# Splitting a normalisation over VectorE and ScalarE, merging two shift vectors, and moving a modulation ahead of the decay factors

## The chip, the cores and the metric

The kernel runs on one core of a Trainium2 chip. The metric is the device time of one execution in microseconds (us); smaller is better. Engine names: PE is TensorE, DVE is VectorE, ACT is ScalarE, POOL is GpSimd, SP is SyncE.

## The reference, cut to what matters

One block of a network on x of 16 sequences, 256 tokens and 128 channels, all in float32:

```python
h = layernorm(x) * (1 + ca) + sa            # "norm 1", then the modulation of it
x = x + ga * attn(h)                        # RWKV-like: k, v, r projections, decay recurrence, Wo
h = layernorm(x) * (1 + cb) + sb            # "norm 2"
x = x + gb * moe(h)                         # 8 experts, 2 chosen for each token
# in attn, for each channel, step by step over time:
q  = max(p, u + k_t);  y = (exp(p-q)*a + exp(u+k_t-q)*v_t) / (exp(p-q)*b + exp(u+k_t-q))
q2 = max(p + w, k_t);  a, b, p = exp(p+w-q2)*a + exp(k_t-q2)*v_t, exp(p+w-q2)*b + exp(k_t-q2), q2
out = (sigmoid(r) * y) @ Wo.T
```

layernorm subtracts the row's mean and multiplies by one over its standard deviation. As scale and bias that is `x * rstd + shift` with `shift = -mean * rstd`.

## The kernel before, in words

The 4096 tokens are cut into 8 chunks of 512 (4 tiles of 128 tokens, 2 sequences). The **front** is a software pipeline of 8 steps, c = 0 to 7. Step c does the recurrence of chunk c; besides, it normalises, turns and modulates chunk c+2 (norm 1) and does norm 2, the second modulation, the router's logits and the copy of the rows for chunk c-1. Every second step (c = 3, 5, then 6 and 7) also runs a round of the router on DVE in small instructions, dealt out one at a time by `go()` between the large ones. POOL then scatters the rows to the experts with indirect DMAs, 16 for a pair of chunks, and SP loads the first tiles of expert rows once the first two rounds have landed. After the front comes the **tile loop**: 39 tiles of 256 expert rows, each 48 first-layer matmul instructions and 16 of the second layer on PE, with the weights split into a high and a low part by ACT and DVE.

The order on each engine is written out by hand; engines meet at semaphores. What touches the change:

- ACT, `step` (L817): `factors(c, 1)` (L794, L796), `inv_std` (L760, L762: rstd for chunk c+2 and chunk c-1 in one pair of instructions), `take_x1` (L765: x after attention, from PSUM), rtop (L828), rexp (L830), `norm1(c+2)` (L778, 4 tiles), `modulate2(c-1)` (L812), lden and gfac (L844, L846), `factors(c+1, 0)` (L787, L788, L791), `modulate1(c+2)` (L803), and the copy of the rows (L859).
- DVE, `step` (L1253): the statistics of chunks c+2 and c-1 (L979, L986), then `states`: fv (L1063), the denominator scan (L1066), `shift1` (L999), `norm2` (L1007, 4 tiles), the numerator scan (L1069); then `means` (L1077 to L1088), `decay_args(c+1)` (L1052, L1057, which gives z), yT (L1300).
- PE, `step` (L569): projections k and r of chunk c+1 (L532, L533; k waits for the modulation of that chunk, r for rtop), x added for the residual (L585), the turning of norm 2's result (L589), the router's ranks (L559 to L566), projection v, logits (L601), the turning back (L609), the turning of chunk c+2 (`turn1`, L526), and the output projection of yT (L619).

At the end of the front `norm2(7)` and ACT's x1 stand between the first tiles' weight splitting (L871, L1320) and SiLU (L914, after a table load L895).

Of the kernel before, what the change touches and what calls it, by code (L numbers as in the profile page):

```python
# [11 lines left out]
ALU = mybir.AluOpType  # L12
ACT = mybir.ActivationFunctionType
AX_X = mybir.AxisListType.X

P = 128
# [6 lines left out]
TILES = CHUNK // P  # L23
NCH = TOKENS // CHUNK
# [42 lines left out]
def block_program(nc, x_d, par_d, wproj_d, gatew_d, w1_d, w3_d, w2_d, cT_d, wmod_d, out_d):  # L67
    with ExitStack() as ctx:
        def sb(name, shape, dt=F32):
            return ctx.enter_context(nc.sbuf_tensor(name, shape, dt))  # L70
# [80 lines left out]
        rstd = sb("rstd", [P, 2, TILES])  # L151
        shift = sb("shift", [P, TILES])
        xn = sb("xn", [P, TILES, C])
# [140 lines left out]
        def par_of(c, odd):  # L294

            return c % 2 if isinstance(c, int) else int(odd)
# [198 lines left out]
        def _(pe):  # L495
# [73 lines left out]
            def step(c, odd=False):  # L569
# [16 lines left out]
                if not is0:  # L586
                    pe.wait_ge(S("xn2_ready"), c)
                    for k in range(TILES):
                        m = pe.transpose(pXn2[:, k * P:(k + 1) * P], xn2[:, k, :], ident[:])  # L589
                    m.then_inc(S("xn2T_ready"), 1)  # L590
                if r is not None:
                    ranks(r)
                if has1:
                    proj_v(c + 1, nxt)
                if not is0:
# [14 lines left out]
                    m.then_inc(S("back_ready"), 1)  # L610
                if has2:
                    turn1(c + 2)
                if isinstance(c, int) and c == 1:
# [28 lines left out]
            def turn_last():  # L642

                pe.wait_ge(S("x1_ready"), NCH)
                pe.wait_ge(S("xn2_ready"), NCH)
                for k in range(TILES):
                    m = pe.transpose(pAttn[:, k * P:(k + 1) * P], xn2[:, k, :], ident[:])
                m.then_inc(S("xn2T_ready"), 1)
# [94 lines left out]
        def _(act):  # L743
# [20 lines left out]
            def take_x1(c):  # L764
                act.activation(xs[:, bass.ds(c * TILES, TILES), :], til(pAttn[:]), ACT.Copy).then_inc(S("x1_ready"), 1)  # L765

            def norm1_first():
                act.wait_ge(S("shift1_ready"), 1)
                for k in range(TILES):
                    m = act.activation(xn[:, k, :], xs[:, k, :], ACT.Identity, scale=rstd[:, 0, k:k + 1], bias=shift[:, k:k + 1])  # L770
                    if k < TILES - 1:
                        m.then_inc(S("xn_tile"), 1)
                m.then_inc(S("xn_ready"), 1)

            def norm1(c):
                act.wait_ge(S("shift1_ready"), c + 1)
                for k in range(TILES):
                    m = act.activation(xn[:, k, :], xs[:, bass.ds(c * TILES + k, 1), :], ACT.Identity,  # L778
                                       scale=rstd[:, 0, k:k + 1], bias=shift[:, k:k + 1])
                m.then_inc(S("xn_ready"), 1)  # L780

            def factors(c, buf, n):
# [34 lines left out]
            def step(c, odd=False):  # L817
# [8 lines left out]
                if has:  # L826
                    act.wait_ge(S("r_ready"), c + 1)
                    act.activation(rtop[:], pR[:], ACT.Relu, bias=rfloor[:, 0:1]).then_inc(S("rtop_ready"), 1)  # L828
                    act.wait_ge(S("rtop_ready"), c + 1)
                    act.activation(rexp[:], rtop[:], ACT.Exp, scale=-1.0, bias=rfloor[:, 0:1]).then_inc(S("rexp_ready"), 1)  # L830
# [11 lines left out]
                if has:  # L842
                    act.wait_ge(S("den_ready"), c + 1)
                    act.activation(lden[:], mean[:, 0, :], ACT.Ln, scale=math.exp(-LOGSHIFT)).then_inc(S("lden_ready"), 1)  # L844
                    act.wait_ge(S("lden_ready"), c + 1)
                    act.activation(gfac[:], lden[:], ACT.Exp, scale=-1.0, bias=logshift[:, 0:1]).then_inc(S("gfac_ready"), 1)  # L846
                if has1:
                    factors(c + 1, 1 - buf, 0)
                if has2:
                    modulate1(c + 2, buf)  # L850
                if not is0:
# [40 lines left out]
            inv_std(NCH + 3, None, NCH - 1)  # L892
            take_x1(NCH - 1)
            likely(ROUNDS - 2)
            act.preload_act_table(ACT.Silu)  # L895
# [58 lines left out]
        def _(dve):  # L954
# [39 lines left out]

            def shift1(c, first=False):
                if not first:
                    dve.wait_ge(S("xn_ready"), c)
                dve.wait_ge(S("rstd_ready"), c + 1)
                dve.scalar_tensor_tensor(shift[:], mv[:, 0, :, 0], -1.0, rstd[:, 0, :], ALU.mult, ALU.mult)\  # L999
                    .then_inc(S("shift1_ready"), 1)  # L1000

            def norm2(c, go):

                dve.wait_ge(S("rstd_ready"), c + 4)
                dve.wait_ge(S("x1_ready"), c + 1)
                for t in range(TILES):
                    m = dve.tensor_scalar(xn2[:, t, :], xs[:, bass.ds(c * TILES + t, 1), :], mv[:, 1, t, 0:1],  # L1007
                                          rstd[:, 1, t:t + 1], ALU.subtract, ALU.mult)
                    if t == TILES // 2:
                        go()  # L1010
                m.then_inc(S("xn2_ready"), 1)
# [8 lines left out]
            m.then_inc(S("wnow_ready"), 1)  # L1020
            shift1(0, first=True)
            dve.wait_ge(S("wnow_ready"), 1)
# [19 lines left out]
            stats1(1)  # L1042
            shift1(1)
            dve.wait_ge(S("edges_ready"), 1)
# [13 lines left out]

            def states(c, buf, go, norms):
# [193 lines left out]
            def step(c, odd=False):  # L1253
# [10 lines left out]
                if not is0:  # L1264
# [3 lines left out]
                    stats2(c - 1, go)  # L1268
                go()
                def norms():  # L1270
                    if has2:
                        shift1(c + 2)
                    if not is0:
                        norm2(c - 1, go)
                    go()

                states(c, par_of(c, odd), go, norms)
                go()
# [198 lines left out]
```

## Time and profile before

| | us |
|---|---|
| median of 3 runs | 344.14 (343.74 to 347.72) |
| profiled execution, its device time | 344.3 |
| its span, first to last instruction | 342.2 |
| mean granted TensorE clock | 0.948 |
| PE busy | 292.4 (85%) |
| DVE busy | 248.8 (73%) |
| ACT busy | 227.5 (66%) |
| POOL busy | 168.1 (49%) |

The span is what the trace shows; 2.1 us of the execution lie outside it. The shares are means over two different parts: the front, up to about 129 us, and the tile loop behind it. A wait in the list of waits is put down to what ended it last.

### The profile page before, as it was taken

The page shows a single profiled execution, that of the slowest core. Times are in us where ns is not written, and L with a number is a line of the kernel's source. Part 1 is how long each engine was busy: PE and PEld are TensorE (multiplying, and loading weights), DVE is VectorE, ACT ScalarE, POOL GpSimd, SP SyncE. Part 2 cuts the span into 40 slices and gives each one's busy share as a digit, 9 for nine tenths or more (in the row PEclk, how much of TensorE's full clock was granted, in tenths as well). Part 3 has the DMA queues.
Part 4 walks back from the last instruction along what each step waited for, and adds up shares of the span by engine and source line. Part 5 has one row for each costly group of instructions (what it writes and reads, how often), then busy time and mean ns, then how long its engine had stood idle before and what let it go on. Part 6 is the DMA issues. An engine that isn't in the chain of part 4 may idle for free.

```text
span 342.2 us, 7150 instructions
## 1 busy us (share of the span) xinstructions
PE 292.4 (85%) x2076; PEld 248.1 (73%) x2076; DVE 248.8 (73%) x650; ACT 227.5 (66%) x420; POOL 168.1 (49%) x179
## 2 busy tenths in 40 slices
PE   8886875878678366999999999999999999999930
PEld 4333533435354165999999999999999999999930
DVE  5699988989999978787666556655565578768631
ACT  4679789697875857587666666677667666766410
POOL 3010000067638787777777855444544455536440
PEclk9998999989989758899999999999999999999995
DMA  7699300011101136114243632212213550160431
GB/s 236 187 318 433 139 0 1 2 38 47 39 17 48 47 85 152 49 49 140 92 110 105 188 102 62 56 42 63 64 56 100 149 147 31 25 230 12 125 109 46
DMA packets 23523, 33.69 MB, mean 98 GB/s; under 512 B 4348, under 2 KB 17315, under 8 KB 23104
## 3 DMA queue, kind: packets, MB, share of 16 engines
q1 hardware_dynamic: 18240, 24.19, 23.7%
q0 software_dynamic: 4544, 8.47, 7.5%
q10 hardware_dynamic: 704, 0.60, 0.5%
q8 instruction: 17, 0.28, 0.3%
q14 instruction: 18, 0.15, 0.1%
HBM read 20.54 MB, written 13.62 MB: 100 GB/s over the span
## 4 chain that ended last, share of the span: by engine, by line
PE 55%; DVE 21%; issue 9%; ACT 8%; DMA 3%; DVEq 1%; POOL 1%; ACTq 1%; POOLq 0%; SPq 0%
PE bank L704 18%; PE bank L691 11%; PE bank L693 10%; PE bank L692 10%; DVE pmax L1052 2%; PE bank L639 2%; DVE arena L1069 2%; DVE xn L1007 2%; PE bank L502 1%; ACT hT L803 1%; DVE arena L1088 1%; ACT hrow L859 1%; DVE arena L1080 1%; DVE arena L1057 1%; DMA hrow<-gate_scratch 1%
## 5 line engine op out<-in xcount | busy, mean ns | idle before, releaser
L466 POOL DMA_INDIRECT choice_rows<-arena,X x78 | 91.4, 1171 | 74.3 <-ACT arena L920 59.3
L691 PE MATMUL bank<-xTh,wh 128*128 128x256 f32 x312 | 95.0, 305 | 1.7 <-DVE xTl L1326 1.7
L693 PE MATMUL bank<-xTh,wl 128*128 128x256 f32 x312 | 88.8, 285 | 0.0
L692 PE MATMUL bank<-xTl,wh 128*128 128x256 f32 x312 | 88.6, 284 | 0.0
L1320 DVE TENSOR_TENSOR wl<-w,wh 128x1024 fp32r<-128x1024 f32 x39 | 47.8, 1225 | 53.1 <-ACT wh L871 40.3
L704 PE MATMUL bank<-w,arena 128*128 x624 | 76.1, 275 | 0.9 <-ACT arena L920 0.9
L704 PEld LDWEIGHTS bank<-w,arena 128*128 128x128 f32 x624 | 73.0, 192 | 1.1 <-issue 1.1
L479 POOL DMA_INDIRECT expert_rows<-hrow,slot x32 | 35.7, 1114 | 56.2 <-issue 56.2
L691 PEld LDWEIGHTS bank<-xTh,wh 128*128 128x128 f32 x312 | 60.1, 192 | 2.6 <-DVE xTl L1326 2.3
L692 PEld LDWEIGHTS bank<-xTl,wh 128*128 128x128 f32 x312 | 60.1, 193 | 0.0
L693 PEld LDWEIGHTS bank<-xTh,wl 128*128 128x128 f32 x312 | 59.9, 192 | 0.0
L871 ACT ACTIVATE wh<-w 128x1024 fp32r x39 | 41.3, 1058 | 27.7 <-PE bank L693 25.2
L1338 DVE TENSOR_TENSOR arena<-arena,bank 128x512 f32<-128x512 f32 x78 | 53.2, 682 | 7.9 <-ACT arena L914 5.9
L914 ACT ACTIVATE arena<-bank 128x512 f32<-128x512 f32 x78 | 46.7, 599 | 17.0 <-PE bank L693 14.2
L532 PE MATMUL bank<-hT,wnow 128*128 128x512 f32 x48 | 28.9, 688 | 15.2 <-ACT hT L803 7.8
L479 POOL DMA_INDIRECT expert_rows<-hrow,slot_last x32 | 34.6, 1082 | 9.6 <-issue 9.4
L920 ACT ACTIVATE arena<-bank,X 128x128 f32<-128x128 f32 x78 | 24.4, 364 | 8.6 <-PE bank L704 6.1
L532 PEld LDWEIGHTS bank<-hT,wnow 128*128 128x128 f32 x48 | 7.9, 204 | 25.9 <-ACT rtop L828 14.0
L533 PE MATMUL bank<-hT,wprev 128*128 128x512 f32 x48 | 26.1, 628 | 0.0
L877 ACT ACTIVATE xTh<-bank 128x256 fp32r<-128x256 f32 x39 | 15.0, 385 | 12.9 <-PE bank L639 12.9
L533 PEld LDWEIGHTS bank<-hT,wprev 128*128 128x128 f32 x48 | 9.9, 205 | 13.0 <-issue 13.0
L1326 DVE TENSOR_TENSOR xTl<-bank,xTh 128x256 fp32r<-128x256 f32 x39 | 16.3, 418 | 2.4 <-ACT xTh L877 2.4
(179 smaller groups left out, 398.8 us busy)
## 6 DMA issues: line engine op xcount, KB each, us to landing
w<-in_w SPq DMA_DIRECT2D x3, 2048.0 KB, 15.3
X<-expert_rows SPq DMA_DIRECT2D x39, 130.0 KB, 2.2
hrow<-choice_rows SPq DMA_DIRECT2D x7, 512.0 KB, 4.4
expert_rows<-padrow SPq DMA_DIRECT2D x16, 130.0 KB, 3.7
out<-xs SPq DMA_DIRECT2D x7, 256.0 KB
choice_rows<-arena,X POOLq DMA_INDIRECT x78, 2.7
arena<-gate_scratch SPq DMA_DIRECT2D x4, 256.0 KB, 3.9
hrow<-gate_scratch SPq DMA_DIRECT2D x2, 384.0 KB, 5.2
```

Source lines behind the costliest of these rows:

```text
L466: pool.indirect_dma_start(y_d, bass.IndirectOffsetOnAxis(ap=X[b][:, k, C:C + 1].bitcast(U32), axis=0), yy[b][:, k, :], None, bounds_check= ...
L479: pool.indirect_dma_start(rows_d, bass.IndirectOffsetOnAxis(ap=places[:, g, t:t + 1].bitcast(U32), axis=0), hrow[:, q % 2, t // TILES, g, ...
L532: pe.matmul(seq2(dst[:]), wnow[:, n, :], hT[:, buf, :, 1:], start=True, stop=False)
L533: pe.matmul(seq2(dst[:]), wprev[:, n, :], hT[:, buf, :, 0:T], start=False, stop=True).then_inc(S(done), 1)
L691: pe.matmul(to, high, xh, start=True, stop=False)
L692: pe.matmul(to, high, xl, start=False, stop=False)
L693: m = pe.matmul(to, low, xh, start=False, stop=True)
L704: m = pe.matmul(pY[:, t * C:(t + 1) * C], hT2[b % 2][:, k, t * P:(t + 1) * P], w2[:, bass.ds(off + k * P, P)], start=k == 0, stop=k == FB - 1)
L871: act.activation(wh[b % 2][:].bitcast(F32R), w13_of[:, :, bass.ds(off, F)], ACT.Copy).then_inc(S("wh_ready"), 1)
L914: act.activation(sg[h][:], pGate[h][:], ACT.Silu).then_inc(S("silu_ready"), 1)
L1320: dve.tensor_tensor(wl[b % 2][:].bitcast(F32R), w13_of[:, :, bass.ds(off, F)], wh[b % 2][:], ALU.subtract)\
L1338: dve.tensor_tensor(hT2[b % 2][:, half, :].rearrange("p k t -> p (k t)"), sg[h][:], pUp[h][:], ALU.mult)\
```

## The change

Three edits. **First**, norm 2 of four tiles is shared: DVE keeps tiles 0 and 1, ACT does tiles 2 and 3 in a new `norm2_late`, placed between rtop and rexp; it needs the shift of chunk c-1 as a bias. PE waits for a further semaphore ahead of the third transpose. **Second**, one instruction on DVE (`shifts`) now computes the shifts of both chunks, c+2 and c-1, and stands before the denominator scan instead of behind it. **Third**, ACT's `modulate1(c+2)` goes ahead of `factors(c+1, 0)`, and PE's `turn1(c+2)` goes from behind the turning back up to right behind the turning of norm 2's result, ahead of ranks, projection v and the logits (in step 0 it stays where it was).

```diff
-        shift = sb("shift", [P, TILES])
+        shift = sb("shift", [P, 2, TILES])
...
                     for k in range(TILES):
+                        if k == HALF:
+                            pe.wait_ge(S("xn2_late"), c)
                         m = pe.transpose(pXn2[:, k * P:(k + 1) * P], xn2[:, k, :], ident[:])
                     m.then_inc(S("xn2T_ready"), 1)
+                    if has2:
+                        turn1(c + 2)
                 if r is not None:
                     ranks(r)
...
-                if has2:
-                    turn1(c + 2)
+                if is0:
+                    turn1(2)
...
+            def norm2_late(c):
+                act.wait_ge(S("shift_ready"), c + 4)
+                act.wait_ge(S("x1_ready"), c + 1)
+                for k in range(HALF, TILES):
+                    m = act.activation(xn2[:, k, :], xs[:, bass.ds(c * TILES + k, 1), :], ACT.Identity,
+                                       scale=rstd[:, 1, k:k + 1], bias=shift[:, 1, k:k + 1])
+                m.then_inc(S("xn2_late"), 1)
...
                     act.activation(rtop[:], pR[:], ACT.Relu, bias=rfloor[:, 0:1]).then_inc(S("rtop_ready"), 1)
+                if not is0:
+                    norm2_late(c - 1)
+                if has:
                     act.wait_ge(S("rtop_ready"), c + 1)
                     act.activation(rexp[:], rtop[:], ACT.Exp, scale=-1.0, bias=rfloor[:, 0:1]).then_inc(S("rexp_ready"), 1)
...
+                if has2:
+                    modulate1(c + 2, buf)
                 if has1:
                     factors(c + 1, 1 - buf, 0)
-                if has2:
-                    modulate1(c + 2, buf)
...
             take_x1(NCH - 1)
+            norm2_late(NCH - 1)
             likely(ROUNDS - 2)
...
+            def shifts(c1, c2):
+                which = slice(0 if c1 is not None else 1, 2 if c2 is not None else 1)
...
+                dve.scalar_tensor_tensor(shift[:, which, :], mv[:, which, :, 0], -1.0, rstd[:, which, :], ALU.mult, ALU.mult)\
+                    .then_inc(S("shift_ready"), 1)
...
-                for t in range(TILES):
+                for t in range(HALF):
                     m = dve.tensor_scalar(xn2[:, t, :], xs[:, bass.ds(c * TILES + t, 1), :], mv[:, 1, t, 0:1],
                                           rstd[:, 1, t:t + 1], ALU.subtract, ALU.mult)
-                    if t == TILES // 2:
+                    if t == 0:
                         go()
...
                 dve.tensor_tensor(fv, f2, pV[:], ALU.mult).then_inc(S("fv_ready"), 1)
                 go()
-
+                shifts_now()
                 dve.tensor_tensor_scan(state[:, 0, 1:], f1, f2, 0.0, ALU.mult, ALU.add)
                 norms()
...
+            shifts(None, NCH - 1)
             norm2(NCH - 1, lambda: None)
```

## Rows read from the trace of the kernel before

**Rows 1.** The page's part 2, busy tenths in 40 slices of the span

```profile
PE   8886875878678366999999999999999999999930
DVE  5699988989999978787666556655565578768631
```

**Rows 2.** Waits: who waited for whom, us in total, times, longest

```profile
ACT arena L787 <- DVE arena L1057: 8.1, 8, 1.9
```

**Rows 3.** Timeline of DVE, step 4: start us, us, line, operation

```profile
72.04 0.38 DVE L986 BATCH_NORM_AGGREGATE mv<-bn 128x2 f32<-128x6 f32 x4
...
72.93 1.22 DVE L1066 TENSOR_TENSOR_SCAN arena<-arena 128x512 f32<-128x512 f32 x1
74.07 0.14 DVE L999 SCALAR_TENSOR_TENSOR shift<-mv,rstd 128x4 f32<-128x4 f32 x1
74.57 1.11 DVE L1007 TENSOR_SCALAR xn<-xs,mv,rstd 128x128 f32 x4 [0.37 <-ACT xs L765]
75.60 1.22 DVE L1069 TENSOR_TENSOR_SCAN arena<-arena 128x512 f32<-128x512 f32 x1
```

**Rows 4.** Timeline of ACT: end of step 3, and step 4

```profile
67.78 0.72 ACT L787 ACTIVATE arena<-arena,edecay 128x512 f32<-128x512 f32 x1 [1.85 <-DVE arena L1057]
...
70.11 1.00 ACT L803 ACTIVATE hT<-bank,mods 128x256 f32<-128x256 f32 x2
71.01 1.02 ACT L859 ACTIVATE hrow<-bank 128x1024 f32 x1
...
73.62 0.21 ACT L762 ACTIVATE rstd<-lnv 128x8 f32<-128x8 f32 x1
73.74 0.60 ACT L765 ACTIVATE xs<-bank 128x512 f32 x1
74.23 0.68 ACT L828 ACTIVATE rtop<-bank,rfloor 128x512 f32<-128x512 f32 x1
...
75.58 1.63 ACT L778 ACTIVATE xn<-xs,shift,rstd 128x128 f32 x4
78.51 1.02 ACT L812 ACTIVATE h2T<-bank,mods 128x256 f32<-128x256 f32 x2 [1.30 <-PE bank L589]
...
80.08 0.72 ACT L846 ACTIVATE gfac<-lden,logshift 128x512 f32<-128x512 f32 x1
81.35 0.72 ACT L787 ACTIVATE arena<-arena,edecay 128x512 f32<-128x512 f32 x1 [0.55 <-DVE arena L1057]
```

**Rows 5.** Timeline of PE: step 4, step 5 and the start of step 6

```profile
77.65 0.60 PE L589 MATMUL bank<-ident,xn 128*128 128x128 f32 x4
88.53 1.13 PE L532 MATMUL bank<-hT,wnow 128*128 128x512 f32 x2 [1.80 <-ACT rtop L828]
98.58 2.07 PE L619 MATMUL bank<-wog,yT 128*128 x8 [1.90 <-DVE yT L1300]
```

**Rows 6.** Windows of PE: stretch, us, busy (instructions), granted clock, DMA share, GB/s

```profile
99.00:100.00 1.00, 1.00 (x6) 0.50 0.00 0
```

**Rows 7.** Timeline: POOL's second round, SP's first tile loads, PE's first tile

```profile
98.62 0.97 POOL L479 DMA_INDIRECT expert_rows<-hrow,slot  x1 [4.96 <-issue]
...
124.41 9.68 SPq L337 DMA_DIRECT2D X<-expert_rows  x9
126.86 0.63 PE L639 MATMUL bank<-ident,X 128*128 128x128 f32 x2
```

**Rows 8.** Timeline, end of the front: PE, DVE and ACT

```profile
127.28 1.91 PE L619 MATMUL bank<-wog,yT 128*128 128x128 f32 x8
130.05 0.89 DVE L979 BATCH_NORM_STATS2 bn<-bank 128x6 f32<-128x128 f32 x4
132.80 1.11 DVE L1007 TENSOR_SCALAR xn<-xs,mv,rstd 128x128 f32<-128x128 f32 x4 [0.42 <-ACT xs L765]
134.14 0.60 ACT L914 ACTIVATE arena<-bank 128x512 f32<-128x512 f32 x1
136.03 0.58 PE L691 MATMUL bank<-xTh,wh 128*128 128x256 f32 x1 [1.34 <-DVE xTl L1326]
```

More of the change, by code:

```diff
@@ L646, in turn_last @@
                 for k in range(TILES):
+                    if k == HALF:
+                        pe.wait_ge(S("xn2_late"), NCH)
                     m = pe.transpose(pAttn[:, k * P:(k + 1) * P], xn2[:, k, :], ident[:])
@@ L767, in norm1_first @@
             def norm1_first():
-                act.wait_ge(S("shift1_ready"), 1)
+                act.wait_ge(S("shift_ready"), 1)
                 for k in range(TILES):
-                    m = act.activation(xn[:, k, :], xs[:, k, :], ACT.Identity, scale=rstd[:, 0, k:k + 1], bias=shift[:, k:k + 1])
+                    m = act.activation(xn[:, k, :], xs[:, k, :], ACT.Identity, scale=rstd[:, 0, k:k + 1], bias=shift[:, 0, k:k + 1])
                     if k < TILES - 1:
@@ L775, in norm1 @@
             def norm1(c):
-                act.wait_ge(S("shift1_ready"), c + 1)
+                act.wait_ge(S("shift_ready"), c + 1)
                 for k in range(TILES):
                     m = act.activation(xn[:, k, :], xs[:, bass.ds(c * TILES + k, 1), :], ACT.Identity,
-                                       scale=rstd[:, 0, k:k + 1], bias=shift[:, k:k + 1])
+                                       scale=rstd[:, 0, k:k + 1], bias=shift[:, 0, k:k + 1])
                 m.then_inc(S("xn_ready"), 1)
+            def norm2_late(c):
[5 more added lines that the diff above has]
+                m.then_inc(S("xn2_late"), 1)
             def factors(c, buf, n):
@@ L993, in stats2 @@
                 stats(c, 1, lambda k: pAttn[:, k * P:(k + 1) * P], bn2, "stats2", "moments2_ready", go)
[L995 to L1000, printed above, removed]
+            def shifts(c1, c2):
+                which = slice(0 if c1 is not None else 1, 2 if c2 is not None else 1)
+                if c1 is not None:
+                    if not (isinstance(c1, int) and c1 == 0):
+                        dve.wait_ge(S("xn_ready"), c1)
+                    dve.wait_ge(S("rstd_ready"), c1 + 1)
+                if c2 is not None:
+                    if not (isinstance(c2, int) and c2 == 0):
+                        dve.wait_ge(S("xn2_late"), c2)
+                    dve.wait_ge(S("rstd_ready"), c2 + 4)
+                dve.scalar_tensor_tensor(shift[:, which, :], mv[:, which, :, 0], -1.0, rstd[:, which, :], ALU.mult, ALU.mult)\
+                    .then_inc(S("shift_ready"), 1)
             def norm2(c, go):
@@ L1020, in _ @@
             m.then_inc(S("wnow_ready"), 1)
-            shift1(0, first=True)
+            shifts(0, None)
             dve.wait_ge(S("wnow_ready"), 1)
@@ L1042, in _ @@
             stats1(1)
-            shift1(1)
+            shifts(1, None)
             dve.wait_ge(S("edges_ready"), 1)
@@ L1057, in decay_args, with states @@
                 dve.tensor_tensor(seq2(z[:]), seq2(pK[:]), pmax[:, :, 0:T], ALU.subtract).then_inc(S("z_ready"), 1)
-            def states(c, buf, go, norms):
+            def states(c, buf, go, shifts_now, norms):
                 f1, f2 = fac[:, buf, 0, :], fac[:, buf, 1, :]
@@ L1269, in step, with shifts_now @@
                 go()
+                def shifts_now():
+                    if has2 or not is0:
+                        shifts(c + 2 if has2 else None, None if is0 else c - 1)
                 def norms():
-                    if has2:
-                        shift1(c + 2)
                     if not is0:
@@ L1275, in norms @@
                     go()
-                states(c, par_of(c, odd), go, norms)
+                states(c, par_of(c, odd), go, shifts_now, norms)
                 go()
```

## The prediction

> **What bounds the kernel now.** I read the page's slices first: PE is at 9 tenths or more in every slice from about 145 us to 330 us, while DVE is the fuller engine in most of the slices before [rows 1]. So the span is a front of some 129 us, in which DVE and ACT hand work to each other, and a tile loop at PE's pace. The change lies in the front only (its last piece at the seam), so its worth is the time by which the tile loop starts earlier.
>
> In the front I read the waits, then the timeline of one step. The one that matters most is ACT's: its decay factors wait for z from DVE, 8.1 us in 8 steps [rows 2]; DVE in turn waits for ACT's rstd and x1. Step 4 shows the circle. ACT starts the factors at 67.78 when z is there, goes through modulation and row copy, and has rstd at 73.83 [rows 4]. DVE has ended its statistics at 72.42 and works through fv, the scan and the shift; it waits 0.37 us for x1, does norm 2 from 74.57 and starts the numerator scan at 75.60 [rows 3]. From there DVE runs unbroken to z, and ACT starts the next factors at 81.35 [rows 4]. ACT waits 1.85 us ahead of the factors in a router step (3, 5) and 0.55 in a step without one [rows 4]. Neither engine has much slack: what is taken off one shows only until the other is late.
>
> **The change part by part**, in step 4.
>
> *Modulation moved ahead of the factors.* Between z and rstd ACT has, among others, the two modulating instructions, 70.11 to 71.01 start to start, 0.90 us [rows 4]. That stretch falls from 6.05 us (67.78 to 73.83) to 5.15. The 0.90 goes ahead of z. In a router step the wait there was 1.85: free. In the others ACT's own queue counts: x1 starts at 73.74, gfac at 80.08; with gfac's 0.66 ACT gets to the moved modulation at 80.74 and to the factors at 81.64, not 81.35. So such a step pays 0.3 and gets 0.9: 0.6 net, and its period is that of ACT's queue, 12.97 us instead of 13.6 (81.35 less 67.78).
>
> *Turning moved on PE.* Four transposes take up to 0.60 us [rows 5] and now stand ahead of ranks, projection v and logits. They need norm 1 of chunk c+2: it ends at 77.21 before [rows 4], 0.8 later (below) 78.0, and PE ends turning norm 2's result at 78.25 [rows 5]. So PE doesn't wait, and what is queued behind it (v is used a step later, the logits copy after yT) has room of the size of that 0.6. I take nothing; if that cover were gone, 0.6 per step. No DMA is moved; POOL's scatters follow their weights as before.
>
> *Two tiles of norm 2 to ACT.* ACT's norm 1 tiles take 1.63 us for four, about 0.40 each [rows 4]; DVE's norm 2 takes 1.03 for four, start to start with the scan, 0.26 each [rows 3]. So DVE loses 0.52 and ACT gets 0.80. ACT's 0.80 stands between rtop and rexp, ahead of a wait of 1.30 us for PE [rows 4]; that wait runs from rtop's end over projection r to the turning, and none of it moves. So the 0.80 is covered while PE takes its 3.6 us (rtop's end 74.91 to 78.51); with the cover gone it costs 0.80 in each of the steps that ACT sets.
>
> The Trainium skill ("ScalarE: Activation LUTs", Rules for kernel authors) says multiplying and adding belong on VectorE and not on ScalarE, which speaks against this edit. The rows agree on the price, 0.40 against 0.26 a tile; by the rule alone, 2 x 0.40 less 2 x 0.26 over seven steps would be a loss of 2 us, if the exposed work were ACT's.
>
> *One instruction for both shifts, ahead of the scan.* It adds no instruction in steps 1 to 5 and one (0.14 us [rows 3]) in steps 6, 7 and at the seam. But DVE now waits for rstd ahead of the denominator scan (about 1.07 us); queued behind are that scan, norm 2 and the numerator scan, and ACT's norm2_late, rexp and norm 1 wait for the shift. Before, rstd (73.83) to the numerator scan (75.60) was 1.77 us: x1, then four tiles. After, it is 0.05 of handing over, shift 0.14, scan 1.07, two tiles 0.52: 1.78. So where rstd comes last, the split of norm 2 gains nothing on DVE, and its 0.52 is paid to the scan that has moved behind the wait. Where DVE is last (steps 6 and 7) it gains 0.52 less 0.14.
>
> **The sum.** I carry both engines through, as us earlier than before.
> - Step 1: rstd 0.9 less 0.3 of step 0 (an estimate by step 4's rows), but DVE's statistics end close behind: 0.3 to 0.5. Step 2: ACT's period again, 0.6 more. Step 3: x1 at 1.2, z (of chunk 4, the router step) at 1.2.
> - Step 4: rstd wants to be 1.2 + 0.9 earlier, at 71.73, but the statistics end at 72.42 - 1.2 = 71.22, and 0.55 of inv_std and 0.05 to hand over gives 71.85: 2.0 earlier. Numerator scan 2.0. The factors then follow ACT's queue: 79.8, 1.55 earlier.
> - Step 5: rstd 2.45; the router step hides the modulation: z and the router's weights 2.5.
>
> From there a third party sets the pace. POOL's second round starts at 98.62, once those weights are there, and issues without a break; its last row lands just before SP's first tile load at 124.41; PE turns that tile at 126.86, 2.45 us after the load was issued [rows 7]. In PE's queue the output projection of chunk 7 stands behind. Its turning back of chunk 6 waits for DVE, and DVE would be some 3.3 earlier by then (2.5 plus twice 0.38), so POOL's chain decides: 2.5.
>
> *The seam.* Before, norm 2 of chunk 7 starts at 132.80; ACT loads the SiLU table and runs the first SiLU at 134.14, and PE goes on with the second tile at 136.03 [rows 8]. ACT now has 0.80 of norm2_late ahead of the table load: SiLU starts at 134.94 and ends at 135.54. DVE used to be ready for it 1.03 of norm 2 and some 1.2 of a weight split after 132.80, about 135.0. I charge 0.5 (bounds: nothing, and the whole 0.80). Against it stands a gain: the output projection of chunk 7 ends at 129.19, but DVE takes its statistics at 130.05 [rows 8], as router pieces queued ahead had waited for the first tile on ACT, behind the row copy. The row copy moves with DVE's 3.3, so most of these 0.86 goes (bounds 0 and 0.86); I take 0.7. Together 2.5 + 0.7 - 0.5 = 2.7.
>
> The tile loop keeps its length: tile 9, the first that needs the later scatters, rides on the same POOL chain. So span 342.2 - 2.7 = 339.5, with the 2.1 outside it **341.6 us** (the profiled execution, 344.3, is within 0.2 of the median 344.14). That is 0.8%; about 2% (6.9 us) is what a measurement of this kernel can tell from no change.
>
> **Rivals.**
> - *ACT is the bound, and the gain shrinks.* The 0.80 isn't covered by PE's turning, or PE's 0.6 is exposed. For it: ACT has 1.85 us of waits in a plain step (1.30 and 0.55) and receives 1.70 there. Against it: the order above, where no wait moves. Price: 0.8 in steps 1, 2 and 4, 2.4 us, which leaves 0.3: 344.0. Chance 0.2.
> - *Slower: PE's clock in the new gap.* With the modulation early, PE does projection k at once and then waits for rtop in one gap, about 1.5 + 1.8 less what is gained, some 2.5 us, where it had two shorter ones. The output projection at 98.58, behind a gap of 1.90 [rows 5], ran at a granted clock of 0.50, the 1.2 GHz level [rows 6]. If projection r, residual and turning fall to half speed, the path from rtop to modulate2 (3.6 us) grows by 1.65 in steps 2, 4 and 5 (an estimate: half of a low stretch of 3.3 us, twice the 1.65 of work in it); 5.0 less 2.7 is 2.3 slower: 346.6. It decides from 0.55 us of lengthening in a plain step. Against: behind the gap of 1.80 in step 5 a projection half took 1.13 us, full speed [rows 5]. Chance 0.13.
>
> The Trainium skill ("TensorE: Matmul & The Clock Gate", the table of rules) wants no long idle gaps between bursts of matmuls, or the array falls back to half its clock; by it this rival gets likelier with the joined gap, which is why it has more than a token chance.
> - *More.* POOL's irregular issues or the seam fall well, and the DVE chain's 3.3 to 4.3 comes through: 340.0. Chance 0.12.
> - *It doesn't do what it says*: the modulation finds nothing turned and blocks the factors. It would show as a wait on PE's L526; price as the first rival, chance inside it.
>
> The forecast, 340.7 to 343.2, has 0.55. The range takes it, the first rival and the better part of "more" and ends at 344.8: 339.8 to 344.8. Faster by over 2% would take 4 us more than any case here: 0.03. Slower by over 2%: 351.0, four of the clock's losses more: 0.03. Within: 0.94.
>
> **What would show it.** Right: the modulation ahead of the factors without a wait on PE; x1 to x1 of plain steps near 13.0 us; DVE waiting 0.5 to 1 us for rstd ahead of the denominator scan; the first tile load near 121.9; PE's first tile loop piece 2.7 earlier. Wrong: a granted clock of half in steps 2, 4 or 5 around projection r, the table load pushing the seam by more than 0.5, or the tile loop picking up a new stall.

## The result and the profile after

The change makes the kernel slower: 347.16 us median (343.60 to 351.68, 20 runs) against 344.13 (343.14 to 347.72, 20 runs). The ratio is 1.0061, 95% interval 1.004 to 1.0081, so about 2.1 us (1.4 to 2.8); 341.6 had been forecast. The medians of all executions lie 3.0 us apart. A ratio, here and below, leaves out executions more than 1.5% above the fastest of their kernel (two of the changed kernel's 20, later four of e1's 12 and one each of the 12 of e12 and e15), while medians and ranges are of all. The profiled execution took 345.64 us with a span of 343.6, so the trace below shows somewhat less than the median's loss.

First the page's slices, as in [rows 1], with the clock's row; below it the clock's row of the kernel before.

```profile
PE   6965966967868476999999999999999999999930
DVE  4689988999799977668665556555655587768631
PEclk9999999899699658699999999999999999999995
```

```profile
PEclk9998999989989758899999999999999999999995
```

The tile loop is as full as before. A slice is 8.6 us. The clock dips in slices 8, 11, 14, 15, 16 and 17: step 3, step 5, the last two steps and the seam. The kernel before dips too, less at the places of steps 3 and 5 (slices 9 and 12), about as much in 14 to 16, and less in 17.

Now the steps. DVE in step 4 (start us, us, line, operation), which answers to [rows 3]:

```profile
73.28 0.17 DVE L1023 SCALAR_TENSOR_TENSOR shift<-mv,rstd 128x8 f32<-128x8 f32 x1 [0.17 <-ACT rstd L768]
73.37 1.22 DVE L1090 TENSOR_TENSOR_SCAN arena<-arena 128x512 f32<-128x512 f32 x1
74.50 0.58 DVE L1031 TENSOR_SCALAR xn<-xs,mv,rstd 128x128 f32 x2
75.00 1.22 DVE L1093 TENSOR_TENSOR_SCAN arena<-arena 128x512 f32<-128x512 f32 x1
```

ACT from the end of step 3, which answers to [rows 4]:

```profile
67.90 0.71 ACT L801 ACTIVATE arena<-arena,edecay 128x512 f32<-128x512 f32 x1
...
72.94 0.21 ACT L768 ACTIVATE rstd<-lnv 128x8 f32<-128x8 f32 x1
73.07 0.60 ACT L771 ACTIVATE xs<-bank 128x512 f32 x1
73.56 0.68 ACT L842 ACTIVATE rtop<-bank,rfloor 128x512 f32<-128x512 f32 x1
74.13 0.87 ACT L792 ACTIVATE xn<-xs,shift,rstd 128x128 f32 x2
...
77.83 1.02 ACT L826 ACTIVATE h2T<-bank,mods 128x256 f32<-128x256 f32 x2 [0.68 <-PE bank L591]
...
80.03 1.00 ACT L817 ACTIVATE hT<-bank,mods 128x256 f32<-128x256 f32 x2
80.93 0.71 ACT L801 ACTIVATE arena<-arena,edecay 128x512 f32<-128x512 f32 x1
```

The mechanism works as drawn. Factors to rstd's end takes 5.25 us (67.90 to 73.15) and not 6.05; rstd's end to the numerator scan is 1.85; the modulation waits for nobody; two tiles of norm 2 are covered by the wait for PE, down from 1.30 to 0.68. From x1 to x1 (73.07 to 85.96) the plain step takes 12.89 us, where it took 13.56.

Step 5 is another matter. PE around projection r, then ACT:

```profile
87.18 2.07 PE L532 MATMUL bank<-hT,wnow 128*128 128x512 f32 x2 [2.85 <-ACT rtop L842]
89.05 1.91 PE L533 MATMUL bank<-hT,wprev 128*128 128x512 f32 x2
90.76 1.91 PE L585 MATMUL bank<-xs,ident 128*128 x2
92.47 1.05 PE L591 MATMUL bank<-ident,xn 128*128 128x128 f32 x4
```

```profile
93.71 1.02 ACT L826 ACTIVATE h2T<-bank,mods 128x256 f32<-128x256 f32 x2 [3.67 <-PE bank L591]
```

And PE's windows (stretch, us, busy, granted clock, DMA share, GB/s):

```profile
86.00:94.00 8.00, 6.82 (x22) 0.57 0.13 42
```

In [rows 5] the same projection half took 1.13 us behind a wait of 1.80. Now PE has waited 2.85 us in one piece (projection k is already done, so its two gaps have joined), and then everything up to the turning runs at the 1.2 GHz level. modulate2 waits 3.67 us, and the next x1, of chunk 5, comes at 103.34 (before: 103.41), although the one ahead of it (85.96 against 87.30) had been 1.3 us early. Step 3 has the same fall, and modulate2 waits 2.08 us there, but it costs nothing: from x1 of chunk 2 to x1 of chunk 3 this kernel takes 14.62 us, as e5 below does with that stretch at full clock.

Step 0 has a loss that no part of the prediction charged. DVE, first in the kernel before, then in the changed one:

```profile
18.00 0.65 DVE L1063 TENSOR_TENSOR arena<-arena,bank 128x512 f32<-128x512 f32 x1
18.57 1.22 DVE L1066 TENSOR_TENSOR_SCAN arena<-arena 128x512 f32<-128x512 f32 x1
19.73 0.18 DVE L999 SCALAR_TENSOR_TENSOR shift<-mv,rstd 128x4 f32<-128x4 f32 x1
19.84 1.21 DVE L1069 TENSOR_TENSOR_SCAN arena<-arena 128x512 f32<-128x512 f32 x1
```

```profile
18.80 0.65 DVE L1087 TENSOR_TENSOR arena<-arena,bank 128x512 f32<-128x512 f32 x1
20.46 0.16 DVE L1023 SCALAR_TENSOR_TENSOR shift<-mv,rstd 128x4 f32<-128x4 f32 x1 [1.01 <-ACT rstd L768]
20.54 1.22 DVE L1090 TENSOR_TENSOR_SCAN arena<-arena 128x512 f32<-128x512 f32 x1
21.68 1.20 DVE L1093 TENSOR_TENSOR_SCAN arena<-arena 128x512 f32<-128x512 f32 x1
```

There is no norm 2 in step 0 to be halved, and the scan that used to fill the wait for rstd now stands behind it: from fv to the numerator scan it is 2.88 us instead of 1.84. That fv itself starts 0.80 later (18.80 against 18.00) is not the reordering's: it varies from 17.77 to 18.98 over the traces of all the kernels below.

Last the seam, on ACT, PE and in PE's windows; this answers to [rows 8]:

```profile
132.32 0.88 ACT L792 ACTIVATE xn<-xs,shift,rstd 128x128 f32<-128x128 f32 x2
133.11 0.24 ACT L882 ACTIVATE dexp<-dif 128x64 f32<-128x64 f32 x1
133.36 1.28 ACT L913 ACT_TABLE_LOAD   x1
134.66 0.60 ACT L932 ACTIVATE arena<-bank 128x512 f32<-128x512 f32 x1
```

```profile
136.36 0.39 PE L697 MATMUL bank<-xTh,wh 128*128 128x256 f32 x1 [2.64 <-DVE xTl L1352]
```

```profile
134.00:142.00 8.00, 5.59 (x36) 0.73 0.16 53
```

The kernel before has, on ACT and in the same window of PE:

```profile
132.10 0.58 ACT L765 ACTIVATE xs<-bank 128x512 f32<-128x512 f32 x1
```

```profile
134.00:142.00 8.00, 6.48 (x46) 0.79 0.27 78
```

x1 of chunk 7 (131.65) to PE's second tile takes 4.71 us instead of 3.93; PE's wait there is 2.64 instead of 1.34 [rows 8]; and the first tiles run partly at the lower clock. They did so in the kernel before too, but for less time: granted clock over 134 to 150 us 0.79 now, 0.89 before.

The rows of POOL and SP that answer to [rows 7]:

```profile
98.88 0.98 POOL L479 DMA_INDIRECT expert_rows<-hrow,slot  x1 [5.71 <-issue]
```

```profile
122.35 6.99 SPq L337 DMA_DIRECT2D X<-expert_rows  x7
```

```profile
125.55 1.11 PE L613 MATMUL bank<-ident,h2T 128*128 128x128 f32 x4 [1.29 <-DVE base L1247]
126.45 0.64 PE L643 MATMUL bank<-ident,X 128*128 128x128 f32 x2
```

POOL started 0.26 later than before and SP could load 2.06 earlier: the chain that I took for the pace setter has slack, and its length varies by 2 us.

### The profile page after: what moved, and what is told of

It reads as the page before. It is cut to its first block, busy times and chain, and to the rows that moved or that the text cites. A ratio compares the mean times of both kernels' runs of the same rounds, so it can differ in the third digit from the quotient of the medians.

```text
span 343.6 us, 7168 instructions
## 1 busy us (share of the span) xinstructions
PE 292.3 (85%) x2076; PEld 249.9 (73%) x2076; DVE 245.1 (71%) x637; ACT 232.1 (68%) x436; POOL 163.8 (48%) x179
## 4 chain that ended last, share of the span: by engine, by line
PE 61%; DVE 15%; ACT 10%; issue 7%; DMA 3%; POOL 1%; DVEq 1%; ACTq 0%; SPq 0%; POOLq 0%
PE bank L710 19%; PE bank L697 11%; PE bank L699 11%; PE bank L698 11%; PE bank L643 2%; PE bank L532 2%; DVE pmax L1076 2%; DVE bn L997 2%; PE bank L533 2%; DMA wproj<-in_wproj 1%; ACT hT L817 1%; PE bank L585 1%; ACT hrow L876 1%; DVE arena L1093 1%; POOL choice_rows L466 1%
## 5 line engine op out<-in xcount | busy, mean ns | idle before, releaser
L466 POOL DMA_INDIRECT choice_rows<-arena,X x78 | 89.7, 1149 | 78.4 <-ACT arena L938 63.7
L479 POOL DMA_INDIRECT expert_rows<-hrow,slot x32 | 33.3, 1041 | 55.3 <-issue 55.3
L532 PE MATMUL bank<-hT,wnow 128*128 128x512 f32 x48 | 27.7, 660 | 18.0 <-ACT rtop L842 14.7
```

What stands on the lines that cost most here:

```text
L466: pool.indirect_dma_start(y_d, bass.IndirectOffsetOnAxis(ap=X[b][:, k, C:C + 1].bitcast(U32), axis=0), yy[b][:, k, :], None, bounds_check= ...
L479: pool.indirect_dma_start(rows_d, bass.IndirectOffsetOnAxis(ap=places[:, g, t:t + 1].bitcast(U32), axis=0), hrow[:, q % 2, t // TILES, g, ...
L532: pe.matmul(seq2(dst[:]), wnow[:, n, :], hT[:, buf, :, 1:], start=True, stop=False)
```

## The experiments

Theory C: PE's joined gap lowers its clock. Theory A: the 0.8 us of norm 2 on ACT is what costs. After the first four runs theory D was added: step 0 and the seam cost what the steps gained. Every ratio is to the kernel before, with its 95% interval. Where two changed kernels are compared, the difference is that of their ratios, and the interval given with it is an estimate from the two. A dummy matmul multiplies ones by ones into a bank that nobody reads.

**e1, the third edit alone on the kernel before.** 345.08 us, ratio 0.9975 (0.9941 to 1.0009).

```diff
+                    if has2:
+                        turn1(c + 2)          # behind the turning of norm 2
...
+                if has2:
+                    modulate1(c + 2, buf)
                 if has1:
                     factors(c + 1, 1 - buf, 0)
```

> The kernel before with the third edit alone: the modulation ahead of the decay factors on ACT, the turning of that chunk ahead of ranks and projection v on PE. Theory C (the joined gap of PE, about 2.8 us between projection k and projection r, lets its clock fall to the 1.2 GHz level in one or two steps, and projection r, residual and turning then hold up modulate2): this edit alone makes the joined gap, so the profile shows a wait of modulate2 for PE of over 3 us in at least one of steps 2 to 5, granted clock 0.5 at projection r there, and the time is as of the changed kernel or up to 2 us less, 344 to 347. Theory A (ACT's additional 0.8 us of norm 2 is what costs): this edit alone is faster than before by 1.5 to 3 us, 341 to 342.5.

PE around projection r of step 3, and ACT behind it:

```profile
59.80 2.07 PE L532 MATMUL bank<-hT,wnow 128*128 128x512 f32 x2 [3.24 <-ACT rtop L830]
61.67 1.73 PE L533 MATMUL bank<-hT,wprev 128*128 128x512 f32 x2
```

```profile
64.89 1.02 ACT L814 ACTIVATE h2T<-bank,mods 128x256 f32<-128x256 f32 x2 [2.84 <-PE bank L589]
```

The clock's fall is there without any split norm, in steps 3 and 6, partly in step 2. The time decides less: its twelve executions lie between 341.66 and 348.51 us, within C's 344 to 347 by the median and below it by the ratio. So C's mechanism is there; whether it is the whole loss, this run doesn't tell. A's 1.5 to 3 us of gain didn't come.

**e2, the first two edits alone.** 346.15 us, 1.0066 (1.003 to 1.0102): as slow as the whole change.

```diff
-                    if has2:
-                        turn1(c + 2)          # back to its old place, and so modulate1
```

> The changed kernel with the third edit undone: norm 2 shared and both shifts ahead of the scan, but modulation and turning where they were before. Theory C: no joined gap, PE's gaps stay near 1.5 and 1.8 us, the clock at projection r stays at 1.0, and since where rstd comes last the split gives nothing on DVE, the time is within 1 us of before (343.5 to 345). Theory A: the 0.8 us on ACT and the wait for rstd ahead of the scan cost 2 us or more, 346 to 348.

The loss is there without a joined gap, so C alone isn't the cause. The number lies in A's range, but A's mechanism doesn't: from x1 of chunk 0 to x1 of chunk 7 this kernel takes 100.55 us, the kernel before 100.82. The steps lose nothing. What is lost lies ahead (step 0: fv to the numerator scan 2.84 us instead of 1.84; x1 of chunk 0 comes 1.3 later) and at the seam (4.71 instead of 3.93), where the rest behind it is no longer than before (205.9 against 206.2).

**e3, the changed kernel with 8 dummy matmuls in the joined gap.** 343.85 us, 0.9989 (0.9958 to 1.0021).

```diff
                     proj_k(c + 1, nxt)
+                    idle_work(8)
                     proj_r(c + 1, nxt)
```

> The changed kernel, and PE runs 8 dummy matmuls (ones by ones into the bank that the turning fills later, 512 columns, about 0.21 us each) between projection k and projection r of each step: 1.7 us of the joined gap of 2.8 is filled; nothing else changes. Theory C: no stretch at the lower clock in steps 2 to 6, modulate2 waits under 1 us for PE, and the front is 2.5 to 4 us shorter than that of the changed kernel: 341 to 343.5, below before. Theory A: the dummies change nothing or cost a little, 346 to 348.

Work that computes nothing takes 2.5 us off (1.0061 to 0.9989; 1.2 to 3.8 us), a little less than C expected. The low stretch at projection r is gone from steps 3 and 5. But the trace doesn't show the gain in the steps: they take 98.81 us, as in the changed kernel (98.82). In step 3 the clock now falls at the next gap, at the output projection:

```profile
68.96 2.02 PE L624 MATMUL bank<-wog,yT 128*128 x8 [2.34 <-DVE yT L1327]
```

(In the changed kernel it took 1.15 behind a wait of 1.45.) DVE waits 0.92 us for it, and step 3 takes 15.49 us instead of 14.62. What this execution gained on the changed one lies in the first tiles, at full clock behind the same wait of 2.65 us, and 0.9 us ahead of step 1. So e3 shows that filling pays, and not where.

**e5, the changed kernel with the gap in two pieces.** 344.17 us, 1.0002 (0.9967 to 1.0037).

```diff
+                    if not is0:
+                        pe.wait_ge(S("facs_ready"), c * 2 + 1)
                     proj_k(c + 1, nxt)
```

> The changed kernel, and PE's projection k also waits for the decay factors of the chunk that is being worked on (from step 1 on): it starts about 2.3 us after the factors do, as it did before, so that the joined gap is two shorter ones again; no work is added. Theory C: the gap ahead of projection r falls to under 2 us, the clock mostly stays up there, and the time is 341.5 to 344.5. If it is the amount of idle time and not its being in one piece that lets the clock fall, the time is as of the changed kernel, 346 to 348. Theory A: no change, 346 to 348.

PE and ACT in step 5, where the changed kernel had 2.85 and 3.67:

```profile
86.67 1.13 PE L532 MATMUL bank<-hT,wnow 128*128 128x512 f32 x2 [1.80 <-ACT rtop L844]
```

```profile
90.14 1.02 ACT L828 ACTIVATE h2T<-bank,mods 128x256 f32<-128x256 f32 x2 [0.61 <-PE bank L593]
```

PE does no more work and starts projection k later, and the kernel is 2.0 us faster (0.6 to 3.4). A wait added to an engine can pay. In the traces it is step 5 that gets shorter, 15.90 us instead of 17.38; all the steps together take 1.0 less. The clock still falls in step 6, where the gap stayed in one piece of 2.84:

```profile
102.55 2.08 PE L532 MATMUL bank<-hT,wnow 128*128 128x512 f32 x2 [2.84 <-ACT rtop L844]
```

**e6, e1 with the gap in two pieces.** 343.5 us, 0.9977 (0.9949 to 1.0006). Its edit is e5's on e1.

> The kernel before with the third edit alone (modulation and turning early), and PE's projection k waits for the decay factors too, so that PE's idle time stays in two pieces; norm 2 stays whole on DVE. Theory D (three things make the changed kernel slow: the joined gap with its lower clock, the shifts ahead of the scan in step 0, and the late part of norm 2 ahead of the SiLU table load at the seam; the early modulation itself is worth nearly 3 us): x1 of chunk 6 comes 2.3 to 2.9 us earlier than in the kernel before, counted from x1 of chunk 0, the first wait at the seam stays at 1.3 us, and the time is 341 to 342.3. If the split of norm 2 is needed for the gain, x1 of chunk 6 comes under 1 us earlier and the time is 343 to 344.5.

Inconclusive by its time. In its trace the plain steps take 12.9 us, but the profiled run started 2.3 us late, and a low stretch in step 6, where the gap was still in one piece, let modulate2 wait 5.66 us for PE; the step took 16.01 us, where the kernel before takes 14.31. Between x1 of chunk 0 and of chunk 7 it takes 99.47. x1 of chunk 6 comes 1.3 us earlier counted from x1 of chunk 0, short of the 2.3 that D expected.

**e7, e5 with the scan first in step 0.** 343.13 us, 0.9973 (0.9945 to 1.0).

```diff
+                if not zero:
+                    shifts_now()
                 dve.tensor_tensor_scan(state[:, 0, 1:], f1, f2, 0.0, ALU.mult, ALU.add)
+                if zero:
+                    shifts_now()
```

> The changed kernel with two gaps, and in step 0 alone the shift stands behind the denominator scan again. Theory D: from the first weights on DVE to x1 of chunk 0 it takes 0.8 us less than in the changed kernel with two gaps (26.3 becomes 25.5), and the time falls by about as much, to about 343.4. If the later start is only the DMA's: no difference in that stretch.

```profile
18.13 0.66 DVE L1089 TENSOR_TENSOR arena<-arena,bank 128x512 f32<-128x512 f32 x1
18.70 1.22 DVE L1094 TENSOR_TENSOR_SCAN arena<-arena 128x512 f32<-128x512 f32 x1
19.84 0.14 DVE L1025 SCALAR_TENSOR_TENSOR shift<-mv,rstd 128x4 f32<-128x4 f32 x1
19.89 1.22 DVE L1099 TENSOR_TENSOR_SCAN arena<-arena 128x512 f32<-128x512 f32 x1
```

fv to the numerator scan is 1.76 us, against 2.88 in the changed kernel, and the median falls by 1.0 to e5. By the runs alone that isn't clear of nothing (0.5 slower to 2.5 faster); the trace shows it directly: the order in step 0 costs 1.0 us.

**e8, e5 with norm 2 of the last chunk whole on DVE.** 341.59 us, 0.9924 (0.9892 to 0.9956).

```diff
             take_x1(NCH - 1)
-            norm2_late(NCH - 1)
...
-            shifts(None, NCH - 1)
-            norm2(NCH - 1, lambda: None)      # 2 tiles
+            norm2(NCH - 1, lambda: None, TILES)
```

> The changed kernel with two gaps, and norm 2 of the last chunk alone is whole on DVE again, so that nothing new stands ahead of the SiLU table load. Theory D: x1 of chunk 7 to the second tile on PE takes 3.9 us instead of 4.7, the wait on PE there is 1.3 us instead of 2.65, and the time falls by 0.8 to 2 us (more where the longer wait had let PE's clock fall for the first tiles), to 342.2 to 343.4. If the seam is not what costs: 344.2, no difference.

The largest single step: 2.7 us below e5 (1.1 to 4.3), beyond the upper end of what was expected. x1 of chunk 7 to the second tile is 3.93 us again, which is only 0.8 of it.

**e14, e5 with dummies at the seam.** 341.08 us, 0.9921 (0.9889 to 0.9953).

```diff
                     turn_last()
+                    pe.wait_ge(S("rows_ready"), NCH - 1)
+                    for _ in range(8):
+                        pe.matmul(...)          # ones by ones into a free bank
```

> The changed kernel with two gaps, and 8 dummy matmuls (1.7 us) in PE's wait of 2.65 us at the seam; the late part of norm 2 stays ahead of the SiLU table load. If the clock is most of the seam's loss: granted clock 1.0 from 134 to 150 us, and 342.3 to 343.2, that is 1 to 1.8 us under the kernel with two gaps. If the order alone is the loss: 344.2, unchanged, with the second tile no earlier.

Windows of PE, first e5, then e14:

```profile
134.00:142.00 8.00, 7.24 (x44) 0.63 0.16 52
```

```profile
134.00:142.00 8.00, 7.05 (x65) 1.00 0.15 50
```

Both kernels reach the second tile at the same time (134.72 and 134.65). e14 ends 2.9 us earlier, and by the runs it is 2.8 us faster (1.2 to 4.4), more than expected. The order is the same in both, so this is the clock's. It isn't all of it the change's: the kernel before has a granted clock of 0.89 there, so it loses a part of this too.

**e15, the changed kernel with norm 2 of the last chunk whole, all else as changed.** 343.08 us, 0.9962 (0.9935 to 0.999), its edit that of e8.

> The changed kernel with norm 2 of the last chunk whole on DVE, all else as changed (joined gap, shift first in step 0). If the seam is the largest of the three losses whatever the gaps do: 343.4 to 344.8, at or under before. If its gain in the other pair came from chance in the clock's phases: 345.5 to 346.5.

The seam alone turns the change from 0.6% slower to 0.4% faster: 3.4 us (2.2 to 4.6), the clearest of all these differences, and a little more than expected.

**e12, the same with step 0 mended too.** 342.37 us, 0.9932 (0.9901 to 0.9963).

> The changed kernel with the scan first in step 0 and norm 2 of the last chunk whole on DVE, PE's gap left joined. Theory D: of the loss of 0.6% some 1 us (step 0) and 1 to 2.5 us (seam) go, the clock at projection r still falls in some steps: 342.5 to 344. If step 0 and the seam matter only together with the two gaps: 346.

The median is 0.7 us under e15's, within the interval of both, so step 0's microsecond can't be read from this pair. Its profiled execution was one with low clocks (0.83 in 60 to 70 us and in 100 to 110, 0.76 in 118 to 129), and its steps took 101.72 us.

**e13, the split norm in steps 1 to 7 only, no early modulation.** 342.79 us, 0.9967 (0.9937 to 0.9996).

> The kernel before with norm 2 shared and both shifts ahead of the scan in steps 1 to 7 only: step 0, the seam and the place of modulation and turning are as before. Theory D: where rstd comes last the split gains nothing on DVE, so x1 to x1 of the plain steps stays at 13.5 to 13.7 us, and the time is 343.3 to 344.3, as before. If sharing the norm is a gain in itself: plain steps of 13.0 to 13.3 us and 342 or less. If it is a loss in each step: 345 or more, as with the split kernel.

Two neighbouring x1 on ACT:

```profile
44.80 0.60 ACT L767 ACTIVATE xs<-bank 128x512 f32 x1
...
58.41 0.59 ACT L767 ACTIVATE xs<-bank 128x512 f32 x1
```

13.61 us for a plain step, as before: sharing the norm gains nothing there. It does gain in the last step, where DVE comes last: from x1 of chunk 6 to x1 of chunk 7 this kernel takes 13.96 us, and every kernel with the split 13.94 to 13.97, against 14.32 to 14.39 in the kernels without it. The time is about 1 us under before, lower than expected, though its steps are no shorter (101.03 us from chunk 0 to 7), as the clock fell at projection r of step 6. Its profiled execution had the full clock in the first tiles, so that is where this one gained. By the runs, what the split itself is worth stays open within 1 us.

**e9, e1 with dummies in four of PE's waits.** 340.73 us, 0.991 (0.988 to 0.994).

```diff
+                    idle_work(8)                # between projection k and r
...
+                if r is not None and has1:
+                    idle_work(5)                # ahead of yT
...
+                    if not has1:
+                        idle_work(14)           # ahead of x1 in step 7
```

and the 8 of e14 at the seam.

> The kernel before with the third edit alone, and dummy matmuls in four of PE's waits: 8 between projection k and r in every step, 5 ahead of the wait for yT in steps 3 and 5 and 6, 14 ahead of x1 of chunk 6 in step 7, and 8 at the seam behind the turning of chunk 7. Theory D with the clock as the limit: no stretch under 1.0 of granted clock between 30 and 140 us, the stretch of step 7 at the full clock too (118 to 129 us), and 340 to 341.5, the fastest of all. If PE's clock matters only at projection r: as the kernel with the early modulation and two gaps, 341 to 342.5. If dummies delay real work: 343 or more.

**e10, the kernel before with the dummies of e9 but those at projection r.** 344.0 us, 0.9993 (0.9964 to 1.0023).

> The kernel before, with nothing but dummy matmuls in three of PE's waits (5 ahead of yT in steps 3, 5 and 6, 14 ahead of x1 of chunk 6 in step 7, 8 at the seam). It tells how much of the gain of the filled kernel with early modulation is due to the dummies. Theory D (early modulation is worth nearly 3 us once PE's clock holds): the granted clock is 1.0 up to 115 us and higher than 0.5 in step 7, and the time is 342.5 to 343.8, about 1 us under before. If the dummies did it all: 340.5 to 341.5.

The dummies by themselves give nothing that can be measured (0.2 us where about 1 was expected; a gain up to 1.2 isn't excluded), though the trace shows full clock from 30 to 118 us. So the 2.9 us between e10 and e9 (1.4 to 4.3) are the early modulation's; in the traces the steps take 100.83 and 97.85. (e9's dummies at projection r can't be it: e10 has the full clock there without them.)

**e16, the changed kernel with all the dummies.** 341.97 us, 0.9929 (0.99 to 0.9957).

> The changed kernel with every order as changed, and dummies in all four of PE's waits. Left of the loss are then step 0 (1.0 us) and the seam's order (0.8 us) against a gain of about 4 us of the same kernel with these mended: granted clock 1.0 from 30 to 118 us, and 342.3 to 343.3. If the clock isn't what the joined gap and the seam cost: 345 or more.

Every order as changed, 4.5 us faster than the changed kernel, a little more than expected, though the 1.0 us of step 0 and the 0.8 us of order at the seam are still in it.

**e11, everything mended: e12 with the dummies.** 341.03 us, 0.9907 (0.9873 to 0.9942).

> The changed kernel with the scan first in step 0, norm 2 of the last chunk whole on DVE, and dummies in PE's four waits (8 between projection k and r, and those of the kernel before). Theory D: all three losses of the change are gone, its steps keep 12.9 us in the plain steps: 339 to 340.3, the fastest kernel, 1 us or so under the one that leaves norm 2 on DVE. If the split of norm 2 within the steps is worth nothing: 340.7.

```profile
118.00:129.00 11.00, 7.10 (x47) 0.84 0.50 126
```

Step 7 now runs mostly at the full clock; in the kernel before this stretch had 0.50. e11 and e9 both beat the kernel before by 0.9%, and can't be told from each other; the 339 to 340.3 expected of e11 didn't come, and it is what was expected if the split is worth nothing.

The traces side by side, in us. "Steps" is from x1 of chunk 0 to x1 of chunk 7, "seam" from there to PE's second tile, "rest" from there to the end of the span; "clock" is PE's between 134 and 150 us.

| kernel | steps | seam | rest | clock |
|---|---|---|---|---|
| before | 100.82 | 3.93 | 206.2 | 0.89 |
| changed | 98.82 | 4.71 | 207.2 | 0.79 |
| e1 | 101.13 | 3.93 | 204.9 | 1.00 |
| e2 | 100.55 | 4.71 | 205.9 | 0.89 |
| e3 | 98.81 | 4.72 | 204.3 | 1.00 |
| e5 | 97.84 | 4.72 | 207.4 | 0.79 |
| e6 | 99.47 | 3.93 | 206.1 | 0.89 |
| e7 | 97.37 | 4.72 | 207.2 | 0.79 |
| e8 | 97.94 | 3.93 | 204.6 | 1.00 |
| e9 | 97.85 | 3.96 | 204.9 | 1.00 |
| e10 | 100.83 | 3.96 | 205.2 | 1.00 |
| e11 | 97.39 | 4.14 | 204.4 | 1.00 |
| e12 | 101.72 | 3.93 | 205.8 | 0.89 |
| e13 | 101.03 | 3.93 | 204.5 | 1.00 |
| e14 | 97.81 | 4.71 | 204.6 | 1.00 |
| e15 | 98.57 | 3.93 | 204.7 | 1.00 |
| e16 | 98.84 | 4.71 | 204.6 | 1.00 |

The rest follows the clock: 204.3 to 205.2 us where it is 1.00, 205.8 to 206.2 at 0.89, 207.2 to 207.4 at 0.79. Each row is one execution. The clock follows PE's wait at the seam only in part. Behind 2.65 us it was 0.79 three times (changed, e5, e7), but 0.89 in e2 and 1.00 in e3; behind 1.13 to 1.34 us it was 0.89 three times (before, e6, e12) and 1.00 four times (e1, e8, e13, e15).

## Why the prediction was wrong

*Right: the circle in the steps.* Plain steps at 12.97 us were forecast, 12.89 measured; router steps hide the modulation; where rstd comes last, the split norm brings nothing (e13, 13.61), and where DVE is last it brings 0.4, as forecast, though once and not twice (13.96 against 14.39 from x1 of chunk 6 to 7, nothing from chunk 5 to 6). In the mended kernel e7 the steps take 97.37 us, 3.45 less than before; the prediction had 2.5, plus 0.7 at the last statistics. One sign was missed: DVE's wait for rstd ahead of the denominator scan was to be 0.5 to 1 us and is 0.17 in step 4. The Trainium skill ("ScalarE: Activation LUTs", Rules for kernel authors) says that adding and multiplying belong on VectorE, and the prediction priced that at a loss of 2 us if ACT's time were exposed. In the steps it wasn't: the wait for PE took it, 0.68 left of 1.30. At the seam it was, 4.71 us against 3.93, and there the trace agrees with the rule.

*Wrong: PE's clock, put at nothing in the sum and at 0.13 as a rival.* The part on the turning asked only whether PE has room, and left its clock as it was. The rival in which the joined gap, with projection k done at once, lets the clock fall came true in its mechanism. By the runs the joined gap costs 2.0 us (0.6 to 3.4, e5) or 2.5 (1.2 to 3.8, e3). The trace of the changed kernel shows 1.5 of it, all in step 5. The rival had priced falls in steps 2, 4 and 5 at 1.65 each. They came in steps 3 and 5: in step 3 modulate2 waited 1.5 longer than in e5 and the step's slack took it whole, in step 5 it waited 3.1 longer and the step took 1.5 longer. That the rival's 346.6 stands near the measured 347.16 is luck: its 5.0 us weren't there, and the losses in step 0 and at the seam, which it didn't have, were. The Trainium skill ("TensorE: Matmul & The Clock Gate", Why this matters for your kernels) wants no long idle gaps between bursts of matmuls. The trace agrees here, 2.07 us behind a wait of 2.85 against 1.13 behind 1.80. At the seam of the kernel before a wait of 1.34 was followed by the 1.2 GHz level as well, so a gap need not be long; there the measurement decides.

*Wrong: "I charge 0.5" at the seam.* The order costs 0.8 (4.71 less 3.93), the end of the range that I gave. What wasn't in the sum is that PE's wait grows from 1.34 to 2.64 there, and that the first tiles then run longer at half clock, which makes the rest 1.1 us longer in the trace (207.2 against 206.2). By the runs the seam costs 2.7 us (e8) or 3.4 (e15), the largest of the three losses; e14 gets 2.8 by the clock alone, of which the kernel before was losing a part already. I had weighed the clock at projection r and not here.

*Wrong: "Step 1: rstd 0.9 less 0.3 of step 0".* Step 0 was treated by step 4's rows. It has no norm 2, so its scan moved behind a wait with nothing given back: 1.0 us (2.88 against 1.84 in the traces, and e7).

*Wrong: "POOL's chain decides: 2.5".* The first tile load came 2.06 us earlier, with POOL starting 0.26 later, and PE's first tile only 0.41 earlier (126.45 against 126.86). In both kernels it stands 0.9 us behind the turning back of chunk 6, which waits for DVE, and DVE was 0.4 earlier. So PE's and DVE's queues set that time and not the load.

*The sum.* Changed kernel less kernel before, in the two traces: x1 of chunk 0 comes 1.55 us later (1.0 by the order in step 0, the rest there before it and chance), the steps take 2.0 less, the seam 0.8 more, the rest 1.1 more. That is 1.4 slower, the difference of the spans. By the runs: forecast 2.7 faster, less 2.0 to 2.5 for the joined gap, less 2.2 to 2.9 for the seam (2.7 to 3.4, of which 0.5 were charged), less 1.0 for step 0, is 2.5 to 3.7 slower, where 2.1 was measured (1.4 to 2.8). Each of these pieces is uncertain by 1.2 us or more, so which loss is how large stays open within that.

## What to carry to other kernels

A gap in PE has a price beyond its length. When a change lets PE do one piece of work earlier and so joins two waits, or lengthens a single wait by 1.3 us, look at what PE must do next on the critical path: at half clock the path there took up to 3 us longer here. Splitting the wait again, or filling it with matmuls that nobody reads, made the kernel 2 to 3 us faster in each of three pairs (e5, e3, e14). A single trace can mislead about where: with one gap filled the clock may fall at the next. And a reordering that is right for the loop's middle has to be read again at its first and its last round, where the work that paid for it is missing.

## What the runs showed of the hardware

Behind waits of 1.81 us and less, projection r ran at full speed in every trace. Behind waits of 2.68 to 3.24 us it started at half speed 5 times and at full speed 3 times, and once fell partly, in the changed kernel, e1 and e5. With e6, e8, e12, e14 and e15 it is 10, 5 and 4 of 19, and e13 fell behind 2.25. At other places a shorter wait was enough: in the kernel before, the output projection stands behind 1.90 us both at 69.69, where it took 1.15 us, and at 98.58, where it took 2.07, and the second tile ran at half clock behind 1.34. So the longer wait makes the fall likely and not certain.

It may also make the times scatter: the changed kernel's 20 runs span 8.1 us and those of the kernel before 4.6, while the seven of e14 span 2.2 and the eight of e16 2.1. The counts differ, so this is a hint.

Dummy matmuls that hold the clock don't pay by themselves: e10 kept full clock from 30 to 118 us and in the first tiles, and came out at 0.9993 (0.9964 to 1.0023), so what they gained there is 1.2 us at most. That they pay where PE's next work is on the critical path fits e3 and e14, and is argued, not shown.
